# Two more expert tiles inside an edge loop, and a tail whose stored outputs are summed by three engines

### What is the reference?

```python
x = x + gnn(src, dst, layernorm(x), W1, b1, W2, b2)
xn = layernorm(x)                                  # 6250 x 256
h = (xn @ W_gat).reshape(M, HEADS, NUM_EXPERTS)
e = leaky_relu(a_src[src] + a_dst[dst], 0.2)       # edges and self loops
alpha = softmax of e over the edges of each dst
agg = segment_sum(h[src] * alpha[:, :, None], dst) + b_gat
scores = layernorm(agg, gamma, beta).reshape(M, HEADS, NUM_EXPERTS).mean(1)
topk_s, topk_i = top_k(scores, 2)
w = softmax(topk_s)
for ei in range(4):
    g = where(topk_i == ei, w, 0).sum(-1)
    hh = gelu(xn @ eW1[ei] + eb1[ei])              # 256 -> 512
    out = out + g[..., None] * (hh @ eW2[ei] + eb2[ei])   # 512 -> 256
x = x + out
```

### What does the change do?

Two more tiles (eight pairs) are computed by all four experts in the edge loop, one ahead of its first round and one between rounds 8 and 9 of 19, so 40 tiles pass there and 36 pairs are left for the tail. Two tiles more are stored (30). In the tail VectorE sums 11 of the 15 stored pairs of tiles, from two buffers, with x and the sums in buffers of their own, so that a buffer of outputs is filled again as soon as it has been read. The other four pairs are weighted by ScalarE and added by GpSimd, in turn with the kept tiles. The running costs at which VectorE serves TensorE are 3.1 and 2.4 where they were 3.4 and 2.9. The load of the experts' first weights is asked for earlier.

```diff
-FA = STEPS * EP // NE
-NOUT, KEEP = 28, 13
+LOOPED = STEPS * EP // NE
+EXTRA = (0, 9)
+FA = LOOPED + len(EXTRA)
+NOUT, KEEP = 30, 13
...
-            pool.wait_ge(S["mm"], NT)
             for e in range(NE):
                 pool.dma_start(expert["w1"][:, :, e, :], ew1[e, :, :].rearrange("(c p) f -> p c f", p=P)).then_inc(S["ex"], 16)
+            pool.wait_ge(S["mm"], NT)
...
@@ gat_edges, TensorE @@
+                def extra(x):
+                    n = EXTRA[x] * SETS * EP + x * NE
+                    for e in range(NE):
+                        up(LOOPED + x, n + e, e)
+                        if x or e >= EP:
+                            down(n + e - EP, (e - EP) % NE)
...
+                extra(0)
                 pe.wait_ge(S["id"], 1)
                 step_turn(0, 0)
                 step_turn(1, 1)
                 step_destinations(0, 0, 0)
-                body(0, first=True)
-                with pe.Fori(1, FI - 1) as i:
-                    body(i)
-                body(FI - 1, last=True)
+                with pe.Fori(0, EXTRA[1]) as i:
+                    body(i, NE)
+                extra(1)
+                with pe.Fori(EXTRA[1], FI - 1) as i:
+                    body(i, 2 * NE)
+                body(FI - 1, 2 * NE, last=True)
...
@@ gat_edges, VectorE @@
+                def extra(x):
+                    n = EXTRA[x] * SETS * EP
+                    if x:
+                        for p in range(EP):
+                            output(n - EP + p, NE - EP + p, x * NE)
+                    for e in range(NE):
+                        output(n + e, e, x * NE, LOOPED + x)
...
@@ route @@
-    F = 3
     Q = NOUT // TG
+    QP = 4
+    QV = Q - QP
...
+    NY = NE * D
+    CUT = 11
+    free = [xt_flat[:, c * AGGC:c * AGGC + FA * P] for c in range(DC)]
+    tiles = lambda a, at, n, d: a[:, at:at + n * d].rearrange("p (a d) -> p a d", d=d)
+    ys = [tiles(a, 0, TG, NY) for a in free]
+    xs = [tiles(free[1], TG * NY + 8 * D, TG, D), tiles(room, TG * NX, TG, D)]
+    x_at = [tiles(free[0], TG * NY, CUT, D), tiles(free[1], TG * NY, KEEP + NDIR - CUT, D)]
+    yx = tiles(room, 0, TG, NX)
+    F = len(ys)
...
+    stored = [(0, n) for n in range(QP * TG)]
+    kept = [(1, k) for k in range(KEEP)]
+    POOLED = []
+    while stored or kept:
+        POOLED += stored[:TG] + kept[:2 * TG]
+        stored, kept = stored[TG:], kept[2 * TG:]
...
-            if spent >= 3.4 and done[0] < UK:
+            if spent[0] >= 3.1 and done[0] < UK:
                 output()
...
-            if spent >= 2.9 and done[0] < U:
+            if spent[0] >= 2.4 and done[0] < U:
                 output()
...
-        for q in range(Q):
+        for q in range(QV):
             sp.wait_ge(r_add, (q + 1) * (NE * TG))
             sp.dma_start(out[q * (TG * P):(q + 1) * (TG * P), :].rearrange("(a p) d -> p a d", p=P),
-                         yx[q % F][:, :, NE * D:NX]).then_inc(r_out[q % F], 16)
-            if q >= 1 and q - 1 + F < Q:
-                sp.wait_ge(r_out[(q - 1) % F], ((q - 1) // F + 1) * 16)
-                load(q - 1 + F)
+                         xs[q % F]).then_inc(r_out[q % F], 16)
+            if q + F < QV:
+                load_y(q + F)
+                sp.wait_ge(r_out[q % F], (q // F + 1) * 16)
+                load_x(q + F)
...
@@ route, GpSimd and ScalarE @@
+        def add_stored(n):
+            i, a = divmod(n, TG)
+            q, y = QV + i, yx[:, a, :]
+            x = y[:, NE * D:NX]
+            pool.wait_ge(r_pmul, (n + 1) * NE)
+            nc.gpsimd.tensor_tensor(y[:, 0:2 * D], y[:, 0:2 * D], y[:, 2 * D:4 * D], ALU.add).then_inc(r_padd, 1)
+            for e in range(2):
+                pool.wait_ge(r_padd, n * 3 + e + 1)
+                nc.gpsimd.tensor_tensor(x, x, y[:, e * D:(e + 1) * D], ALU.add).then_inc(r_padd, 1)
+            if a == TG - 1:
...
+                pool.wait_ge(r_pout, (i + 1) * 16)
+                if q + 1 < Q:
+                    load(q + 1)
...
+        def weigh_stored(n):
+            i, a = divmod(n, TG)
+            if a == 0:
+                act.wait_ge(r_pin, (i + 1) * 16)
+            for e in range(NE):
+                y = yx[:, a, e * D:(e + 1) * D]
+                t = (QV + i) * TG + a
+                A.activation(y, y, ACT.Copy, scale=gate[:, t, e:e + 1]).then_inc(r_pmul, 1)
```

More of the change, by code:

```diff
@@ L1785, in gat_edges @@
             W = PIECES * 2 * HEADS
+            PER_LOOP = SETS * EP // NE
             ident_bf = sb("ident_bf", [P, P], BF16, m)
@@ L1831, in _ @@
                 sp.sem_inc(S["yfree"], NE)
[L1832 to L1839, removed]
+                for lo, hi, before in ((0, EXTRA[1] * PER_LOOP, NE), (EXTRA[1] * PER_LOOP, NOUT, 2 * NE)):
+                    with sp.Fori(lo, hi) as i:
+                        for e in range(NE):
+                            n = i * NE + e
+                            sp.wait_ge(S["y"], n + before + 3)
+                            sp.dma_start(yx_dram[bass.ds(i, 1), :, e * D:(e + 1) * D].rearrange("a p d -> (a p) d"),
+                                         y_sb[:, e, :]).then_inc(S["yst"], 16)
+                            sp.wait_ge(S["yst"], (n + 1) * 16)
+                            sp.sem_inc(S["yfree"], 1)
                 left = sp.value_load(ed["left_i"][0:1, 0:1], min_val=0, max_val=1)
@@ L1899, in gelu, with body @@
                     last.then_inc(S["hh"], 1)
-                def body(i, last=False):
+                def extra(x):
+                    for e in range(NE):
+                        gelu(EXTRA[x] * SETS * EP + x * NE + e, e)
+                def body(i, before, last=False):
                     for s in range(SETS):
@@ L1909, in body @@
                         for p in range(EP):
-                            gelu(j * EP + p, (s * EP + p) % NE)
+                            gelu(j * EP + p + before, (s * EP + p) % NE)
                         if not last or s + 2 < SETS:
@@ L1921, in _ @@
                 weights(0, 0)
-                with act.Fori(0, FI - 1) as i:
-                    body(i)
-                body(FI - 1, last=True)
+                with act.Fori(0, EXTRA[1]) as i:
+                    body(i, NE)
+                extra(1)
+                with act.Fori(EXTRA[1], FI - 1) as i:
+                    body(i, 2 * NE)
+                body(FI - 1, 2 * NE, last=True)
                 left = act.value_load(ed["left_i"][0:1, 0:1], min_val=0, max_val=1)
@@ L1944, in _ @@
                 v.tensor_copy(ident_bf[:, :], ident[:, :]).then_inc(S["id"], 1)
-                v.memset(sums[:, :], 0.0).then_inc(S["ev"], 2 * ST)
                 def onehots(j, s):
@@ L1997, in evacuate, with output @@
                                         ALU.add).then_inc(S["ev"], 1)
-                def output(n, e, tile=None):
-                    dve.wait_ge(S["ymm"], n + 3)
+                def output(n, e, before, tile=None):
+                    dve.wait_ge(S["ymm"], n + before + 3)
                     if tile is None:
@@ L2012, in step_exponents, with body @@
                     exponents(s, S["zch"], j, S["z"])
-                def body(i, first=False, last=False, keep=False):
+                def extra(x):
[5 more added lines that the diff above has]
+                        output(n + e, e, x * NE, LOOPED + x)
+                def body(i, before, first=False, last=False, keep=False, fresh=False):
                     for s in range(SETS):
@@ L2025, in body @@
                             step_exponents(i if s + 1 < SETS else i + 1, j + 1, (s + 1) % SETS)
-                        if not first or s > 0:
-                            tile = i * (SETS * EP // NE) + (s - 1) * EP // NE
+                        if not first and not fresh or s > 0:
+                            tile = i * PER_LOOP + (s - 1) * EP // NE
                             for p in range(EP):
-                                output((j - 1) * EP + p, ((s - 1) * EP + p) % NE,
+                                output((j - 1) * EP + p, ((s - 1) * EP + p) % NE, before,
                                        tile if keep and s > 0 or keep == 2 else None)
@@ L2033, in _ @@
                     onehots(j, j)
+                v.memset(sums[:, :], 0.0).then_inc(S["ev"], 2 * ST)
                 step_exponents(0, 0, 0)
-                body(0, first=True)
[L2036 to L2039, removed]
+                extra(0)
+                body(0, NE, first=True)
+                KI = NOUT // PER_LOOP
+                with dve.Fori(1, EXTRA[1]) as i:
+                    body(i, NE)
+                extra(1)
+                body(EXTRA[1], 2 * NE, fresh=True)
+                with dve.Fori(EXTRA[1] + 1, KI) as i:
+                    body(i, 2 * NE)
+                body(KI, 2 * NE, keep=1)
                 with dve.Fori(KI + 1, FI - 1) as i:
-                    body(i, keep=2)
-                body(FI - 1, last=True, keep=2)
+                    body(i, 2 * NE, keep=2)
+                body(FI - 1, 2 * NE, last=True, keep=2)
```

(108 more changed lines are left out.)

### What did one profiled run look like?

The page is one execution under the profiler, slowest core; times in us unless marked ns, Lnnn a source line. Parts: engine busy times, 40 slices in busy tenths (PEclk is TensorE's granted clock), DMA queues, the critical chain, the costliest instruction groups (busy, mean ns, idle before and its releaser), DMA issues. The chain is left out here.

```text
span 2566.0 us, 51399 instructions
## 1 busy us (share of the span) xinstructions
PE 2134.7 (83%) x16664; PEld 1978.3 (77%) x16664; DVE 1477.6 (58%) x4180; ACT 1184.1 (46%) x2826; POOL 1630.1 (64%) x1661
## 2 busy tenths in 40 slices
PE   6668888888899699999666695888888888888889
PEld 5657788887888699999556674787777777777878
DVE  8867757655544555676753255455554554554882
ACT  6333334444443633333333333566656666565532
POOL 6167777766663477777777701777777777776230
PEclk9998899999998899999877787999999999999999
DMA  3233344454444566565533325111111111101470
GB/s 112 68 117 98 100 155 154 155 186 147 141 167 135 177 188 194 182 196 156 192 99 102 105 80 113 27 36 36 34 36 36 34 38 34 14 9 8 159 252 21
DMA packets 176490, 275.52 MB, mean 107 GB/s; under 512 B 67302, under 2 KB 130724, under 8 KB 175172
## 3 DMA queue, kind: packets, MB, share of 16 engines
q0 software_dynamic: 67088, 138.05, 19.1%
q1 hardware_dynamic: 81064, 128.01, 15.3%
q10 hardware_dynamic: 28172, 7.34, 1.3%
HBM read 203.22 MB, written 70.06 MB: 107 GB/s over the span
## 5 line engine op out<-in xcount | busy, mean ns | idle before, releaser
L1850 POOL DMA_INDIRECT nrow<-node_tab,eidx x608 | 578.3, 951 | 203.9 <-issue 184.7
L779 PE MATMUL ps_agg<-oh,msg 128*128 128x128 f32 x3840 | 556.3, 306 | 147.3 <-DMA msg<-table,src_i 138.9
L779 PEld LDWEIGHTS ps_agg<-oh,msg 128*128 128x128 f32 x3840 | 529.6, 219 | 180.6 <-issue 145.7
L887 POOL DMA_INDIRECT msg<-table,src_i x488 | 481.9, 987 | 187.4 <-issue 142.6
L1185 POOL DMA_INDIRECT msg<-table,src_i x472 | 469.0, 994 | 206.5 <-issue 139.2
L2131 PE MATMUL ps_ey<-big,ehid 128*128 128x256 f32 x1216 | 296.5, 387 | 102.0 <-DVE y_keep L2007 101.9
L854 ACT ACTIVATE oh<-iota,nrel 128x128 f32<-128x128 f32 x488 | 156.0, 391 | 401.0 <-PE ps_agg L779 393.9
L2131 PEld LDWEIGHTS ps_ey<-big,ehid 128*128 128x128 f32 x1216 | 221.0, 192 | 138.6 <-issue 88.8
L1157 ACT ACTIVATE oh<-iota,nrel 128x128 f32<-128x128 f32 x472 | 150.7, 390 | 374.2 <-PE ps_agg L779 367.9
L2123 PE MATMUL ps_eh<-agg,big 128*128 (+1 forms) x2432 | 304.9, 279 | 3.0 <-ACT ehid L1897 3.0
L2123 PEld LDWEIGHTS ps_eh<-agg,big 128*128 128x128 f32 x2432 | 290.4, 192 | 14.2 <-ACT ehid L1897 3.3
(11 more groups left out here) (300 smaller groups left out, 3316.8 us busy)
## 6 DMA issues: line engine op xcount, KB each, us to landing
a_tab<-big SPq DMA_DIRECT2D x9, 3136.0 KB
big<-a_tab SPq DMA_DIRECT2D x63, 448.0 KB, 3.7
msg<-table,src_i POOLq DMA_INDIRECT x960, 2.9
yx_dram<-y_keep SPq DMA_DIRECT2D x112, 128.0 KB
agg<-yx_dram SPq DMA_DIRECT2D x10, 1280.0 KB, 6.5
table<-x_sb SPq DMA_DIRECT2D x14, 896.0 KB, 4.1
nrow<-node_tab,eidx POOLq DMA_INDIRECT x608
x_sb<-in_x ACTq DMA_DIRECT2D x2, 3072.0 KB
```

The source lines that it names most:

```text
L779: last = t_.matmul(ps[:, h * WIN:(h + 1) * WIN], msg[:, t, h * P:(h + 1) * P], oh[:, t, :], start=(t == 0), stop=(t == GT - 1), skip_group ...
L887: nc.gpsimd.indirect_dma_start(msg[s][:, t, :], None, g["table1"], bass.IndirectOffsetOnAxis(ap=g["src_i"][:, at:at + 1], axis=0)).then_in ...
L1850: nc.gpsimd.indirect_dma_start(nrow[s][:, t, :], None, node_tab, bass.IndirectOffsetOnAxis(ap=idx[s][:, t:t + 1], axis=0)).then_inc(done, 16)
```

### How long did it take before?

| | before |
|---|---|
| median of 3 runs | 2569.25 us |
| profiled execution, its own time | 2568.01 us |
| span of its trace | 2566.0 us |
| TensorE matmul busy | 2134.7 us (83%) |
| VectorE busy | 1477.6 us (58%) |
| ScalarE busy | 1184.1 us (46%) |
| GpSimd busy | 1630.1 us (64%) |
| mean granted TensorE clock | 0.935 of full |

### What was expected?

GpSimd's gathers bound the loop; TensorE bounds the tail's end, VectorE paces the stretch before. 29 us from eight pairs, a few from pacing, less 0 to 4 us in the loop and some waits: about 28 us, so 2541 us (2528 to 2556).

### Did it help?

New time over old: 0.9901, so faster.

The kernel takes 2545.07 us (median of 6 runs, 2537.25 to 2547.91); the kernel before took 2568.18 us beside it (6 runs). The ratio is 0.9901, with a 95% interval of 0.9882 to 0.9919: some 23 us by the medians. The profiled execution took 2541.8 us, with a span of 2540.1 us and a mean granted clock of 0.944.

The account below looks back on a forecast made before the run.

Parts of the forecast that it names:

- The mechanism: Edge loop and tail: GpSimd's gathers bound the loop, so extra tiles fit there, and TensorE's tail drops from 44 pairs to 36.
- the gain of the shorter pacing: Tail: TensorE served after five of VectorE's multiply-adds rather than six, closer to its own rate; a few us gained.
- the price of handing sums to GpSimd: Tail: GpSimd gets eight more tiles, three additions each, the largest 1.33 us; counted against the gain, without a total.
- 8 x 3.6 = 29 us: End of the tail: eight pairs fewer for TensorE at 3.6 us each, worth 29 us if the stretch ahead doesn't slow.
- The loop's cost: Edge loop: four extra pairs at the start and four in the middle cost 0 to 4 us.
- The forecast's 755 us: Edge loop: 608 indirect gathers back to back on GpSimd take about 755 us whatever TensorE does.
- The reading that ScalarE hands over indices some 17 us ahead: Edge loop: indices written some 17 us before the step's first gather, so about 14 us of extra TensorE work fits.
- the saving on VectorE's sums: Tail ahead of its last 68 us: 88 multiply-adds remain of 112, saving about 14 us of VectorE's time.
- its own rate: Last 68 us of the tail: TensorE alone takes 3.6 us a pair of 24 matmuls.
- this slowing: Tail: VectorE's multiply-adds look slowed while GpSimd adds; named against the gain, with no size given.
- The waits for data from two buffers: Tail: two buffers instead of three, transfers at 258 GB/s already; new waits may take back some microseconds.

### Why was the prediction right, and where its sum was wrong?

The forecast was 2541 us, 28 us less than before; 2545.07 us were measured, some 23 us less. The mechanism was right. That the sum came as close as it did is partly luck: two terms that it had too small, the gain of the shorter pacing (8.6 us of the tail) and the price of handing sums to GpSimd (9.5 us), nearly cancelled.

- **The main cause is that eight pairs of tile and expert have moved from the tail into the edge loop, where they cost nothing.** The forecast named it with 8 x 3.6 = 29 us. With the two extra tiles in the loop and the whole tail as it was, the kernel took 2542.88 us (ratio 0.9912), no more than with the full change (2545.07 us, ratio 0.9901). With the rebuilt tail alone it took 2567.19 us, the time of before (ratio 1.0001). In the traces the tail behind its first sum became 29.6 us shorter (154.0, then 124.4 us), as this term said; the stretch ahead of the first sum became 4.3 us longer.
- **The loop's cost was forecast as 0 to 4 us, and there was none.** GpSimd's 608 gathers, back to back, set its length: 778.0 us before, 775.7 us after with 192 matmuls more. (The forecast's 755 us counted the gathers alone; from the first to the last they took 763 and 761 us, and 15 us follow them.) The reading that ScalarE hands over indices some 17 us ahead, and that about 14 us of extra TensorE work fit in there, was right, and tight: behind the second extra tile a step's indices came only 1.5 us before its first gather (written at 1997.72, used at 1999.26 us), and the lead took ten steps of ten microseconds to grow back.
- **The step that failed is the saving on VectorE's sums.** The forecast took 24 sums fewer as about 14 us less of VectorE's time and expected TensorE to come closer to its own rate, since it is served after five sums instead of six. The 88 sums took 63.1 us, where 112 had taken 65.4 us: 2.3 us less. GpSimd's additions slow down the sums beside them, and the four pairs handed over brought more of these additions: five sums took 2.19 us with GpSimd hardly adding and 5.17 us with it adding. With all of GpSimd's additions cut to 8 columns the same 88 sums took 37.0 us, and the kernel 2534.56 us; with no pair handed over a sum took 0.61 us in the mean instead of 0.72. TensorE stayed at 4.66 us a pair in that stage, before and after (89.0 us for 458 matmuls, then 81.5 us for 420). The forecast named this slowing as a thing against it, but gave it no price.
- **The shorter pacing was worth more than the "few" microseconds forecast, and the hand-over took it back.** With the extra tiles in the loop, the old tail and only the new pacing the kernel took 2533.33 us (ratio 0.9861), some 0.5% under the same kernel with the old pacing (2542.88 us, ratio 0.9912), and its tail was 156.6 us against 165.2 us. With the full change but no pair handed over it took 2529.91 us (ratio 0.9875); its tail was 156.2 us against 165.7 us. So handing four of fifteen pairs to ScalarE and GpSimd costs some 9 us of the tail here. In the traces 4.5 us of it lie ahead of the first sum (41.3 us against 36.8), where VectorE waits for a small row; the other 5 us lie behind it, where TensorE takes 4.66 us a pair instead of 4.14. How those split between GpSimd's additions and the data's way is only partly settled: with the additions cut down, VectorE waited 25.4 us for data instead of 6.4 us.
- **The waits for data from two buffers were forecast as some microseconds.** They didn't grow: VectorE's sums waited 6.4 us for transfers after the change, 8.4 us before it. What did grow is the first wait of the tail, for a small row, from 5.0 to 9.5 us, as GpSimd's first large load runs beside it. With that load put later the wait was 4.9 us again and the tail of the trace 162.3 us instead of 165.7; the kernel took 2547.22 us (ratio 0.9909, 0.9892 to 0.9925), and a gain of 3.4 us is too small to be seen in that interval.

The Trainium skill describes the slowing on its page "SBUF — State Buffer", section "Who interferes with whom": a VectorE instruction with two SBUF inputs and a GpSimd instruction that reads SBUF need the same port, which is an exclusive lock, and the order in which they are issued decides which of them waits. The traces here agree on who is slowed: the sums have both inputs in SBUF and go from 0.44 to 1.03 us each, and the evictions, with one input in PSUM, stay at 0.41 us. That the order decides, no run here shows. The page "Perfetto Trace Analysis" of the Trainium skill, section "Optimizing Scalar/DVE Operations", warns that moving work between these two engines might not help; here the hand-over cost about 9 us of the tail, some 5 us of them from the first sum on.

### What carries over to other kernels?

A loop whose length another engine sets takes extra work for nothing as long as that engine's inputs are handed over far enough ahead; the lead can be read from the timeline (when the input is written, when it is used), and the extra work has to be put in portions that fit into it, far enough apart for the lead to grow back (ten steps here). Before element-wise work is moved from VectorE to GpSimd, look at what VectorE's instructions on SBUF cost while GpSimd adds, and what they cost alone; here a sum costs more than twice as much. Where an engine serves two masters by a fixed plan, as VectorE does here with sums and evictions, try the plan's spacing by itself first: here it was worth 8.6 us of the tail, about as much as the hand-over lost.

### What did the runs show of the hardware?

- GpSimd's addition of 512 columns takes 1.26 us by itself (at 2484.84 us in the kernel after, where VectorE waits for data) and up to 1.45 us beside VectorE's sums, while a sum goes from 0.44 to 1.03 us: most of the price of running side by side falls on VectorE, whose instruction is the shorter one.
- A load of 1280 KB that GpSimd issues as the tail begins (8.1 us to landing) makes the small row that SyncE asks for about a microsecond later take 7.4 us to land, though each is in a queue of its own; with the load put later it is 2.9 us, and 3.0 us in the kernel before.
